# Four-layer GNN kernel: order of the early row copies, the weight loads, the scratch stores and one square root

## The edit

ScalarE's square root (line 1095) moves behind the 14 early `spread_rows`. On SyncE the weight loads move ahead of the first `ext_load`; the six `store_xd` of the early steps are taken out, and all 36 now follow in the main chain, in the odd slots from slot 3 on (chunk k in slot 3 + 2k; before, chunk k stood in slot 2(k - 6) from k = 6 on). The 36 later copy steps are spread over 48 slots (three in four slots) instead of 36.

```diff
         def ext_in_slot(n):
-            return [] if n < 0 else range(min(EXT, EXT_EARLY + n), min(EXT, EXT_EARLY + n + 1))
+            return [] if n < 0 else range(min(EXT, EXT_EARLY + n * 3 // 4), min(EXT, EXT_EARLY + (n + 1) * 3 // 4))
...
             for dst, src in edge_loads:
                 sp.dma_start(dst, src).then_inc(s_e, 16)
+            sp.wait_ge(s_set, N_SET - 1)
+            for dst, src in weight_loads:
+                sp.dma_start(dst, src).then_inc(s_w, 16)
...
-            for b in range(2):
-                ext_load(b)
-            sp.wait_ge(s_set, N_SET - 1)
-            for dst, src in weight_loads:
-                sp.dma_start(dst, src).then_inc(s_w, 16)
-            def store_xd(k):
-
-                sp.wait_ge(P[f"pre{k % 4}"], 64 * (k // 4) + 64)
-                sp.dma_start(xd_d[k], g_all[k % 4][:, 0:CW]).then_inc(P[f"xds{k % 4}"], 16)
...
+            for b in range(2):
+                ext_load(b)
             for b in range(EXT_EARLY):
                 ext_step(b)
-                if b >= 2 and b % 2 == 0:
-                    store_xd(b // 2 - 1)
...
+            def store_xd(k):
+
+                sp.wait_ge(P[f"pre{k % 4}"], 64 * (k // 4) + 64)
+                sp.dma_start(xd_d[k], g_all[k % 4][:, 0:CW]).then_inc(P[f"xds{k % 4}"], 16)
+
             main = sp_chain(MAIN)
             for n in range(MAIN.lo - 1, MAIN.hi + 7):
                 main(n)
                 for b in ext_in_slot(n):
                     ext_step(b)
-                k = EXT_EARLY // 2 - 1 + n // 2
-                if n >= 0 and n % 2 == 0 and k < XD0:
+                k = (n - 3) // 2
+                if n % 2 == 1 and 0 <= k < XD0:
                     store_xd(k)
...
-            act.wait_ge(s_c, C_DD)
-
-            A.activation(s3_c[:, :, :], s2_c[:, :, :], ACT.Sqrt).then_inc(s_ca, 1)
             act.wait_ge(X["zero"], 1)
             for b in range(EXT_EARLY):
                 spread_rows(b)
+            act.wait_ge(s_c, C_DD)
+
+            A.activation(s3_c[:, :, :], s2_c[:, :, :], ACT.Sqrt).then_inc(s_ca, 1)
             act.wait_ge(s_w, ALL_W)
             act.wait_ge(s_prep, PREP_ALL)
```

## What the kernel has to compute

```python
# N = 100000 nodes, E = 25000 edges, 64 features; src, dst are in 0..N-1, dst sorted
def _L0_gnn_ref(x, edge_index, W1, b1, W2, b2):
    h = relu(x @ W1 + b1) @ W2
    deg = segment_sum(ones, dst)            # with self loops
    dinv = where(deg > 0, rsqrt(deg), 0.0)
    return segment_sum(h[src] * (dinv[src] * dinv[dst])[:, None], dst) + b2

x = layernorm(x + _L0_gnn_ref(x, edge_index, ...))               # GCN after an MLP
x = layernorm(x + _L1_gnn_ref(x, edge_index, edge_weight, ...))  # two GCN convolutions
x = layernorm(x + _L2_gnn_ref(x, src, dst, ...))                 # attention over edges
x = layernorm(x + _L3_gnn_ref(x, src, dst, edge_attr_32, ...))   # message MLP, update MLP
return x
```

## The kernel as it stood

| | |
|---|---|
| median of 3 runs | 3309.33 us (3306.17 to 3310.2) |
| the profiled execution | 3306.17 us, span 3304.4 us |
| mean granted TensorE clock | 0.849 |
| busy: PE, DVE, ACT, POOL | 71%, 62%, 42%, 65% |
| DMA busy share in the first five of 40 slices (82.6 us each) | 0.7, 0.8, 0.9, 0.4, 0.2 |
| GB/s in the same slices | 231, 253, 295, 109, 58 |
| POOL's wait for DVE `h_r` (iso blocks) | 54.5 us in 10 waits |
| one copy step to `x_with_info` | loads 448 + 52 KB, stores 476 + 55.2 KB |
| a dense block | columns in 250 KB, rows out 224 + 26 KB, once in 3 slots |
| a destination chunk | gathered 125 KB, stored 125 KB |

### Profiler output for the unedited kernel

The page is one execution under the profiler, slowest core; times in us unless marked ns, Lnnn a source line. Parts: engine busy times, 40 slices in busy tenths (PEclk is TensorE's granted clock), DMA queues, the critical chain, the costliest instruction groups (busy, mean ns, idle before and its releaser), DMA issues.

```text
span 3304.4 us, 40696 instructions
## 1 busy us (share of the span) xinstructions
PE 2332.0 (71%) x11332; PEld 1318.1 (40%) x11332; DVE 2035.8 (62%) x4224; ACT 1390.0 (42%) x2605; POOL 2149.6 (65%) x1658
## 2 busy tenths in 40 slices
PE   0778999797988899566566777578634556666665
PEld 0333444343444577444443344233224423333332
DVE  4468888698888777455555898355457733333332
ACT  2576777565666433122223444355411123232322
POOL 6457877786660005588867887688823268888887
PEclk9889999899999899888888998799855577777777
DMA  7894222144554444234443444233236632222221
GB/s 231 253 295 109 58 56 59 39 105 113 118 116 111 101 101 111 63 87 98 93 92 82 111 110 109 68 93 81 74 97 155 152 76 58 53 52 58 52 58 24
DMA packets 587646, 327.93 MB, mean 99 GB/s; under 512 B 499080, under 2 KB 548710, under 8 KB 587427
## 3 DMA queue, kind: packets, MB, share of 16 engines
q1 hardware_dynamic: 513827, 278.67, 32.1%
q0 software_dynamic: 73600, 46.68, 8.0%
HBM read 188.98 MB, written 135.21 MB: 98 GB/s over the span
## 4 chain that ended last, share of the span: by engine, by line
POOL 49%; issue 17%; DMA 10%; DVE 9%; PE 8%; SPq 4%; ACT 2%; DVEq 0%; ACTq 0%; POOLq 0%
POOL g_row L703 31%; POOL out_rows L710 7%; POOL x_with_info L710 7%; DMA x_with_info<-wide 4%; POOL l_a L703 2%; DMA l_b<-t_x 2%; SPq L588 2%; PE bank L817 2%; DVE rT L1512 2%; PE bank L895 2%; DVE ss L1438 1%; DMA t_x<-x_r 1%; PE pair L875 1%; DMA l_a<-xd_chunks 1%; DVE x_r L1499 1%
## 5 line engine op out<-in xcount | busy, mean ns | idle before, releaser
L703 POOL DMA_INDIRECT g_row<-t_x,gidx x600 | 806.8, 1345 | 237.6 <-issue 203.1
L1128 ACT ACTIVATE hid<-pair,b_up 128x1000 f32<-128x1000 f32 x350 | 378.0, 1080 | 33.7 <-PE pair L876 33.0
L895 PE MATMUL bank<-hid,w_dn 128*64 128x500 f32 x700 | 385.3, 633 | 0.8 <-ACT hid L1128 0.8
L896 PE MATMUL bank<-hid,w_dn 128*64 128x500 f32 x700 | 385.2, 633 | 0.0
L703 POOL DMA_INDIRECT g_row<-x_with_info,src_i x200 | 262.1, 1310 | 114.8 <-issue 56.1
L703 POOL DMA_INDIRECT g_row<-t_h,gidx x200 | 258.8, 1294 | 80.3 <-issue 60.3
L875 PE MATMUL pair<-xT,w_top 64*128 64x500 f32 x500 | 296.3, 674 | 6.4 <-ACT xT L1113 4.5
L876 PE MATMUL pair<-xT,w_bot 64*128 64x500 f32 x500 | 296.3, 674 | 0.0
L710 POOL DMA_INDIRECT out_rows<-n_r,fidx x200 | 251.6, 1258 | 64.7 <-issue 60.6
L817 PE MATMUL bank<-ident,m_r 125*128 125x125 f32 x800 | 142.3, 308 | 206.1 <-DVE m_r L1718 103.0
L710 POOL DMA_INDIRECT x_with_info<-info_r,sidx x200 | 241.5, 1207 | 60.9 <-issue 60.9
(11 more groups left out here) (264 smaller groups left out, 5581.6 us busy)
## 6 DMA issues: line engine op xcount, KB each, us to landing
x_in<-in_x_cols SPq DMA_DIRECT2D x100, 250.0 KB, 3.9
x_with_info<-wide SPq DMA_DIRECT2D x50, 476.0 KB
wide<-in_x SPq DMA_DIRECT2D x50, 448.0 KB
out_rows<-x_r SPq DMA_DIRECT2D x100, 224.0 KB
t_x<-x_r SPq DMA_DIRECT2D x75, 250.0 KB
l_k<-keep_row SPq DMA_DIRECT2D x150, 125.0 KB
t_x<-n_r SPq DMA_DIRECT2D x150, 125.0 KB
l_a<-t_x SPq DMA_DIRECT2D x150, 125.0 KB
```

What stands on the lines that cost most here:

```text
L703: return g.indirect_dma_start(out=to, out_offset=None, in_=table, in_offset=bass.IndirectOffsetOnAxis(ap=index[:, tile:tile + 1], axis=0), ...
L895: T.matmul(run.down[0:D, 0:CH], w_dn[a.stage][:, 0:D], hid[a.b2][:, 0, :], start=True, stop=True)
L896: T.matmul(run.down[D:128, 0:CH], w_dn[a.stage][:, 0:D], hid[a.b2][:, 1, :], start=True, stop=True)\
L1128: A.activation(hid[a.b2][:, :, :], run.up[a.b2][:, :, 0:CH], ACT.Relu, bias=b_up[:, a.stage:a.stage + 1]).then_inc(Cn["hid"], 1)
```

## On the chip

Change in run time: +0.98%.

| | before | after |
|---|---|---|
| median | 3309.76 us (3306.17 to 3315.05, 4 runs) | 3342.73 us (3333.9 to 3351.2, 4 runs) |
| ratio | | 1.0098, 95% interval 1.0068 to 1.0128 |
| profiled execution, span | 3306.17 us, 3304.4 us | 3337.64 us, 3335.8 us |
| granted TensorE clock, mean | 0.849 | 0.848 |
| busy us: PE, DVE, ACT, POOL | 2332.0, 2035.8, 1390.0, 2149.6 | 2321.4, 2034.0, 1391.4, 2143.6 |

The kernel became slower by 33 us, 1.0%. No engine has noticeably more to do (ScalarE's extra 1.4 us is one more table load) and the clock is the same; the time is idle time. The rows of busy tenths on the page after show where: each digit is one of 40 slices of 83.4 us.

What follows compares the result with a forecast made beforehand. GpSimd's first put, held by chunk stores, was taken as the bound: 108 + 176 + 9 + 17 x 3.2 = 347 us, plus 4 and 6.3, near 358 us, 37 us later; forecast 3344 us, range 3322 to 3362.

Steps and rivals of the forecast that it cites:

- the end follows GpSimd's first put: GpSimd's gathers, then its puts: whatever delays the first put, at 320.9 us before, delays the rest of the kernel.
- the square root behind the 14 early copies lays the preparation on VectorE open: Start of main chain: 30.7 us of weight preparation follow the last early copy's end at 76.9 us; slot 0 near 108 us.
- slots with fewer copies go faster: Main slots: 4.6 us with a copy, 3.2 us without; the first 48 slots afterwards take 176 us, 3.7 us each.
- The alternative of a lighter DMA load: Main slots: every slot would run at 3.2 us, leaving 10 to 15 us lost; no chance of its own given.
- the store which releases the last chunk moves from slot 50 to slot 65: SyncE's chunk stores: the releasing store comes at 347 us, putting GpSimd's first put near 358 us instead of 320.9 us.
- the dense slots were to be about 5 us earlier at slot 50: TensorE's dense slots in the main chain: about 5 us earlier at slot 50, although TensorE's wait grows.
- a later put was to move the end by nearly as much: After the first put: 37 us later, with nothing in the isolated blocks giving the time back; forecast 3344 us.
- The strongest way to be faster: Isolated blocks: GpSimd's waits for VectorE absorb its lateness, only the slots' 5 us lead counts, about 3304 us; faster 0.06.

## Review

### Why the prediction was right

The main cause: the change takes the first stores of the gathered destination chunks out of the early copies and begins them in slot 3, so that a chunk is stored 15 slots later than before. GpSimd has four buffers; they were full at 36 us, and its fifth chunk began at 130.6 us, after an idle time of 94.9 us. It then followed the stores up to 290.0 us and had twelve chunks left there; the kernel before had four left at 292.0 us. So GpSimd's first put (its first scatter of per-node information into `x_with_info`, which must wait until all 36 chunks are gathered) came at 366.0 us instead of 320.9 us, and all the rest of the kernel follows that put. The later stores alone, in the kernel before, took 3341.63 us against 3305.08 us (ratio 1.0114, 1.0095 to 1.0134); the whole change measured 1.0098 (1.0068 to 1.0128); with only the stores put back in the kernel after, the ratio was 1.0001 (0.9983 to 1.0018).

Two other parts nearly cancel. The late square root alone, in the kernel before, cost 21 us (3324.72 against 3303.39 us), and the copies in three of four slots alone gained 27 us (3278.49 against 3305.08 us). The product of the three ratios, 1.0056 x 0.9924 x 1.0114, is 1.0093, inside the interval of the whole. The weight loads' place was not tried alone. The three parts alone moved the first put by +19.5, -21.0 and +38.2 us, 36.7 us in sum, and the whole change moved it by 45.1 us; whether the other 8.4 us come from the weight loads or from the parts acting together is open.

Point by point:

- Right: the end follows GpSimd's first put. Over the kernel before, the kernel after and six kernels with one part put back or made alone, this put lay between 299.9 and 385.6 us, and the time from it to the end between 2970 and 2984 us. TensorE's wait for the first gather behind the puts grew from 18.3 to 71.0 us, so the dense slots' lead bought nothing.
- Right: the square root behind the 14 early copies lays the preparation on VectorE open. The last copy ended at 75.5 us (forecast 76.9) and slot 0 began at 108.6 us (forecast 108, before 87.5).
- Right: slots with fewer copies go faster, and the slots kept their forecast times. The store of slot 65 was issued at 345.7 us (forecast 347). With one copy in every slot again the first put came at 385.6 instead of 366.0 us. The alternative of a lighter DMA load, with every slot at 3.2 us, did not happen: slot 0 to the store of slot 49 took 189 us, 3.9 us a slot.
- Wrong: that the store which releases the last chunk moves from slot 50 to slot 65, and with it the first put. The store of slot 65 was issued at 345.7 us, but the last chunk's gathers began only at 359.6 us with no wait for a store before them. The last store that GpSimd waited for was that of slot 43, issued at 282.8 us. From 290.0 us on GpSimd gathered twelve chunks back to back, 76 us at 1.27 us a gather and 0.30 us between them: 6.3 us a chunk, while the stores from slot 43 to slot 65 came every 5.7 us on average. The prediction took the end of the stores' schedule for the limit, and did not lay out GpSimd's own work behind the last store that held it. In the kernel before, too, the last wait was for the store of slot 46 (it ended at 301.5 us), and not for that of slot 50. The first put came at 366.0 us, 8 us later than the forecast 358.
- Wrong in a side figure: the dense slots were to be about 5 us earlier at slot 50. The forecast's own terms give 108 + 176 + 9 + 2 x 3.2 = 299 us against 307.0 us, nearly 8 us earlier; measured, the stores of slots 49 and 51 were issued at 298.0 and 301.2 us. It bought nothing.
- Wrong in size: a later put was to move the end by nearly as much. The put moved by 45.1 us, the first gather landed 43.5 us later, the main chain ended 40.2 us later (1152.6 against 1112.4 us), and the span 31.4 us later. So some 14 us were given back (12 us by the medians), where the forecast had 2 us. A put 8 us later than forecast and a larger return offset each other, so it is in part luck that the forecast of 3344 us lies so close to 3342.73 us. Where the 14 us come from was not settled. About 9 of them lie behind the main chain, in code that the change does not touch, and single executions of one kernel differ by up to 19 us.
- The strongest way to be faster, GpSimd's lateness absorbed by its waits for VectorE later on, did not happen: those waits went from 54.5 to 50.1 us in total.

How a missing store can hold an engine that does not depend on the slots: SyncE issues in program order, and the store of a chunk whose gathers were all issued by 17 us is issued at 124.28 us because it stands in the program behind the early copies and the work of slots 0 to 3. The Trainium skill (DMA: Bandwidth & Descriptors, Anatomy of one DMA) says that any wait on a semaphore happens at the issuing sequencer, before dispatch; this late issue fits that, as it is the issue itself and not the transfer that comes late.

### What to carry to other kernels

When a ring of buffers is drained by stores that another engine's program issues, lay out the producer's own work from the moment the ring first fills: here placing the stores 15 slots later cost 37 us by itself, although in the kernel after GpSimd waited for none of the stores behind slot 43. Judge such a change by the time of the one event that all later work follows (here the first put), and by its parts alone: this change held a gain of 27 us that the other parts hid. A step that starts a serial preparation on another engine, like this square root of 1 us, belongs ahead of work that can run beside the preparation; behind it, it cost 21 us.

### What was not expected of the hardware

The last early copy began later in the kernels with the stores among these copies. With the stores, the weights first and the square root late it began at 81.1 us, and without the stores at 74.5 us. In the kernel before with its stores it began at 75.9 us, and without them at 71.6 us:

```profile
81.10 1.06 ACT L1091 ACTIVATE wide<-wide 125x1024 f32<-125x1024 f32 x1 [3.56 <-DMA x_with_info<-wide]
...
71.58 1.06 ACT L1089 ACTIVATE wide<-wide 125x1024 f32<-125x1024 f32 x1 [1.89 <-DMA x_with_info<-wide]
```

The six stores carry 0.75 MB, which at the 295 GB/s that the DMA engines reached later is an estimated 2.5 us, against the differences of 4.3 and 6.6 us. Each figure is one execution, and the square root's place alone, with the stores kept, moved this copy from 75.9 to 72.8 us. What makes up the rest was not looked into.
